# Reordering the cross-attention stage of a decoder layer on every engine, with three of four shared-expert chunks ahead of the routed experts

## The diff under test

Nothing of the computation changes. TensorE, VectorE, ScalarE and GpSimd get new lists for everything behind the self-attention:

- The norms of chunks 0 and 1 move into the last steps of the self-attention. The output projections of chunks 2 and 3 stand between the query projections of chunks 0 and 1.
- The units of chunks 0 and 1 stand between the query projections of chunks 2 and 3. The units of chunks 2 and 3 stand between the scores and values of chunks 0 and 1. The keys and values of the cross attention are copied, so that the third shared weight can be loaded earlier.
- The second-stage output projections, turns and router products of the later chunks stand between the steps of shared chunk 0. The choice and placement of the experts stand between the steps of shared chunk 1.
- Three shared chunks run ahead of the routed experts and one behind them. GpSimd adds the three shared outputs to the rows. The shared sums lie in two PSUM banks in place of four. All finishing of chunks 0 to 3 happens in the last shared chunk or behind it.

The diff, cut to its core (the helpers that are split into smaller ones, and ScalarE's list in the middle of the cross stage, are left out):

```diff
-FINISH = {(NCH - 2, 4 + part): (0, part) for part in range(TOPK + 2)}
-FINISH.update({(NCH - 1, 4 * n + part): (1 + n, part) for n in range(2) for part in range(TOPK + 2)})
+FINISH = {2: ((0, 0),), 3: ((0, 1), (0, 2)), 4: ((0, 3), (1, 0)), 5: ((1, 1), (1, 2)), 6: ((1, 3), (2, 0)), 7: ((2, 1), (2, 2))}
+COVER = NCH - 1
...
-            add_bias(0)
-            add_bias(1)
-            add_bias(2)
+            for n in range(NCH):
+                add_bias(n)
             scale_cross(0)
-            add_bias(3)
             scale_cross(1)
...
+            pool.wait_ge(scattered, 16 * TOPK * NT)
+            for n in range(COVER):
+                pool.wait_ge(acc_taken, 2 * (n + 1))
+                chunk = rows[:, TPC * n:TPC * (n + 1), :]
+                pool.tensor_tensor(chunk, chunk, shared[:, TPC * n:TPC * (n + 1), :], ALU.add).then_inc(final_step, 1)
...
+                        if isinstance(n, int) and n == NN - 1 and st == 9:
+                            norm(n1, 0)
+                            norm(n1, 1)
...
             self_attention(SELF, ss)
-            norm(n1, 0)
-            norm(n1, 1)
             take_turned(n1, 0)
             take_queries(0)
+            act.wait_ge(ss.values_done, SELF.slots + SELF.ns * NN)
+            act.dma_start(kv_copy, kv).then_inc(kv_in, 16)
+            norm(n1, 2)
             take_turned(n1, 1)
+            norm(n1, 3)
             take_queries(1)
-
             for c in range(CPB):
                 act.wait_ge(ss.o_stored[c], S_OUT * (NN + 1))
             for dst, src in ((sw1_s, sw1), (sw2_s, sw2)):
                 act.dma_start(dst, src.rearrange("(k p) n -> p k n", p=P)).then_inc(shared_w_in, 16)
-            take_cross_tops(0)
-            norm(n1, 2)
+            act.wait_ge(kv_in, 16)
+            act.wait_ge(k2_step, 1 + GH)
+            act.dma_start(sw3_s, sw3.rearrange("(k p) n -> p k n", p=P)).then_inc(shared_w_in, 16)
...
             norm(n2, 0)
+            for g in range(NG):
+                cross_exponentials(3, g)
+            norm(n2, 1)
+            take_turned(n2, 0, 4)
+            take_logits(0)
+            shared_silu(0, 0)
+            shared_silu(0, 1)
+            shared_silu(0, 2)
+            take_turned(n2, 1, 4)
+            take_logits(1)
+            norm(n2, 2)
+            shared_silu(0, 3)
+            shared_silu(0, 4)
+            norm(n2, 3)
+            shared_silu(0, 5)
+            take_turned(n2, 2, 4)
+            take_logits(2)
+            shared_silu(0, 6)
+            take_turned(n2, 3, 4)
+            take_logits(3)
+            act.wait_ge(logits_taken, NCH)
+            act.activation(scores, scores, ACT.Sigmoid).then_inc(scores_done, 1)
+            shared_silu(0, 7)
+            for n in range(1, COVER):
                 for h in range(FH // P):
+                    shared_silu(n, h)
...
-            act.wait_ge(acc_taken, 4 * NCH // 2)
+            act.wait_ge(acc_taken, 2 * COVER)
...
-            for n in range(NCH // 2, NCH):
-                shared_chunk(n)
+            for h in range(FH // P):
+                shared_silu(COVER, h)
+                for chunk, part in FINISH.get(h, ()):
+                    if part == TOPK:
+                        norm(n3, chunk)
             norm(n3, NCH - 1)
...
-            pe.wait_ge(n1.added, AHEAD * TPC)
+                mm.then_inc(logits_ready, 1)
+
+
             turn(n1, 0)
             pe.wait_ge(n1.turned_taken, KD)
             pe.wait_ge(ss.o_taken, 1 + CPB * NN)
-            project_queries(0)
+            for g in range(NG):
+                project_queries(0, g)
+            out_projection(n1, 2, wo_s, ss.o_stored[0], S_OUT * (NN + 1))
+            out_projection(n1, 3, wo_s, ss.o_stored[1], S_OUT * (NN + 1))
+            pe.wait_ge(n1.added, NT)
             turn(n1, 1)
             pe.wait_ge(n1.turned_taken, 2 * KD)
-            project_queries(1)
+            for g in range(NG):
+                project_queries(1, g)
+
+
             pe.wait_ge(ss.exp_done, 2 * SELF.ns * NN)
             pe.wait_ge(k2_step, 1 + GH)
-            cross_units(0)
-
-            out_projection(n1, 2, wo_s, ss.o_stored[2 % CPB], S_OUT * (NN + 1))
-
-            pe.wait_ge(cs.queries_taken, 2 * NG)
-            turn_cross_tops(0)
-            cross_units(1)
-            turn(n1, 2)
-            pe.wait_ge(n1.turned_taken, 3 * KD)
-
-            pe.wait_ge(cs.tops_taken, 1)
-            project_queries(2)
-
-            pe.wait_ge(cs.queries_taken, 3 * NG)
-            turn_cross_tops(1)
-
-            pe.wait_ge(cs.unit_taken, 2 * 2 * NG)
-            cross_attention(0)
-            out_projection(n1, 3, wo_s, ss.o_stored[3 % CPB], S_OUT * (NN + 1))
-
-            pe.wait_ge(cs.exp_done, 2 * NG)
-            cross_units(2)
-            turn(n1, 3)
-            pe.wait_ge(n1.turned_taken, 4 * KD)
-
-            pe.wait_ge(cs.tops_taken, 2)
-            pe.wait_ge(cs.o_taken, NG)
-            project_queries(3)
-
-            pe.wait_ge(cs.queries_taken, 4 * NG)
-            turn_cross_tops(2)
-
-            pe.wait_ge(cs.unit_taken, 3 * 2 * NG)
-            cross_attention(1)
-
-            pe.wait_ge(cs.exp_done, 2 * 2 * NG)
-            cross_units(3)
+            for n in range(CPB):
+                turn(n1, CPB + n)
+                pe.wait_ge(n1.turned_taken, KD * (CPB + n + 1))
+                if n:
+                    pe.wait_ge(cs.tops_taken, n)
+                for g in range(NG):
+                    project_queries(CPB + n, g)
+                    for v in range(2):
+                        cross_unit(n, g, v, 2 + 2 * v, 2)
+
+                pe.wait_ge(cs.queries_taken, NG * (CPB + n + 1))
+                turn_cross_tops(n)
+
+
+            pe.wait_ge(kv_in, 16)
+            for n in range(CPB):
+                pe.wait_ge(cs.top_rows_in[n], 16 * GH)
+                for g in range(NG):
+                    cross_scores(n, g)
+                    cross_unit(CPB + n, g, 0, 0, 1)
+                    if n or g:
+                        cross_values(*divmod(NG * n + g - 1, NG))
+                    cross_unit(CPB + n, g, 1, 0, 1)
+                    if n and g == 1:
+
+                        pe.wait_ge(cs.tops_taken, 2)
+                        turn_cross_tops(2)
+            cross_values(1, NG - 1)
+            pe.wait_ge(cs.unit_taken, 2 * NG * NCH)
             out_projection(n2, 0, wxo_s, oxT_in[0], X_OUT)
 
             pe.wait_ge(cs.tops_taken, 3)
             turn_cross_tops(3)
-
-            pe.wait_ge(cs.unit_taken, 4 * 2 * NG)
-            cross_attention(2)
-            turn(n2, 0)
-
-            pe.wait_ge(cs.tops_taken, 4)
+            for n in range(CPB, NCH):
+                pe.wait_ge(cs.top_rows_in[n], 16 * GH)
+                for g in range(NG):
+                    cross_scores(n, g)
+                    if g:
+                        cross_values(n, g - 1)
+                cross_values(n, NG - 1)
+                if n == CPB:
+                    out_projection(n2, 1, wxo_s, oxT_in[1], X_OUT)
+
+
+            pe.wait_ge(cs.exp_done, 2 * NG * NCH)
+            turn(n2, 0, 4)
             route(0)
...
+            def shared_step(n, h):
                 hs = FH // P
+                if h < hs:
+
+                    pe.wait_ge(hid_done, hs * n + max(0, h - 1))
+                    for w, ws in enumerate((sw1_s, sw2_s)):
+                        for k in range(KD):
+                            mm = pe.matmul(PS[:, 2 * (h % 2) + w, :], ws[:, k, h * P:(h + 1) * P],
+                                           feat_b[:, k, n * CH:(n + 1) * CH], start=(k == 0), stop=(k == KD - 1))
+                        mm.then_inc(hid_ready, 1)
+                if h:
+                    pe.wait_ge(hid_done, hs * n + h)
+                    if h == 1:
+                        pe.wait_ge(acc_taken, 2 * n)
+                    for u in range(TPC):
+
+                        mm = pe.matmul(PS[:, 6 + u // 2, u % 2 * D:(u % 2 + 1) * D], hidT[:, (h - 1) % 4, u * P:(u + 1) * P], sw3_s[:, h - 1, :],
+                                       start=(h == 1 and u % 2 == 0), stop=(h == hs), skip_group_check=True)
+                    mm.then_inc(down_done, 1)
+
+
+            pe.wait_ge(shared_w_in, 48)
+            pe.wait_ge(n2.added, 2 * TPC)
+            pe.wait_ge(cs.o_taken, NG * NCH)
+            pe.wait_ge(cs.tops_taken, NCH)
+            shared_step(0, 0)
+            shared_step(0, 1)
+
+            pe.wait_ge(logits_taken, 1)
+            out_projection(n2, 2, wxo_s, oxT_in[2], X_OUT, 4)
+            shared_step(0, 2)
+            pe.wait_ge(n2.added, 3 * TPC)
+            turn(n2, 1, 4)
+            route(1)
+            shared_step(0, 3)
+
+            pe.wait_ge(logits_taken, 2)
+            out_projection(n2, 3, wxo_s, oxT_in[3], X_OUT, 4)
+            shared_step(0, 4)
+            shared_step(0, 5)
+            pe.wait_ge(n2.added, NT)
+            turn(n2, 2, 4)
+            route(2)
+            shared_step(0, 6)
+
+            pe.wait_ge(logits_taken, 3)
```

(221 more changed lines are left out.)

274 lines of the change are left out of this document (101 added, 173 removed).

## What the kernel has to compute

```python
def attn(x):                       # gated queries, causal softmax, 16 heads
    q, k, v = split(x @ w_qkv); q = q * gate
    return softmax_causal(q @ k.T / 4) @ v @ w_out
def xattn(q, ctx):                 # 77 keys and values per sequence, masked
    return softmax((q @ Wq.T + bq) @ (ctx @ Wk.T + bk).T / 4) @ (ctx @ Wv.T + bv) @ Wo.T + bo
def ffn(x):                        # one shared expert (H=1024), 16 routed (RH=256), top 2
    shared = silu(x @ sw1) * (x @ sw2) @ sw3
    scores = sigmoid(x @ router_w); top_idx = top2(scores + expert_bias)
    gates = scores at top_idx, 0 elsewhere
    return shared + sum_e gates[:, e] * (silu(x @ w1[e]) * (x @ w2[e]) @ w3[e])
x = layernorm(x + attn(x)); x = layernorm(x + xattn(x, ctx)); x = layernorm(x + ffn(x))
```

## The kernel as it stood

| | |
|---|---|
| median of 3 runs | 898.98 us (898.07 to 900.15) |
| the profiled execution's own time | 899.18 us |
| its span | 897.4 us, granted TensorE clock 0.928 |
| TensorE matmuls busy | 784.0 us, 87% of the span |
| VectorE, ScalarE, GpSimd busy | 464.9, 304.7, 173.2 us |
| chain that ended last, by engine | PE 70%, DVE 15%, issue 6%, ACT 3%, DMA 3% |

### Profiler output for the unedited kernel

The page is one execution under the profiler, slowest core; times in us unless marked ns, Lnnn a source line. Parts: engine busy times, 40 slices in busy tenths (PEclk is TensorE's granted clock), DMA queues, the critical chain, the costliest instruction groups (busy, mean ns, idle before and its releaser), DMA issues.

```text
span 897.4 us, 12771 instructions
## 1 busy us (share of the span) xinstructions
PE 784.0 (87%) x3844; PEld 409.3 (46%) x3877; DVE 464.9 (52%) x972; ACT 304.7 (34%) x469; POOL 173.2 (19%) x201
## 2 busy tenths in 40 slices
PE   5967699999999996978788676799999999989996
PEld 2633233333333332452524435455656666655553
DVE  2647698888889934151525334531123334331556
ACT  1522245665566565205053230211112222211221
POOL 4424022213112222110100010175000000007600
PEclk8989699999999998988889778799999999999998
DMA  8465805533542022110000129722012222213301
GB/s 275 146 141 144 162 7 114 114 76 57 112 97 59 13 46 47 55 41 7 19 8 19 24 64 349 230 101 88 0 41 89 82 88 87 88 64 100 111 24 47
DMA packets 79295, 77.17 MB, mean 86 GB/s; under 512 B 33470, under 2 KB 71179, under 8 KB 77707
## 3 DMA queue, kind: packets, MB, share of 16 engines
q1 hardware_dynamic: 70716, 61.80, 26.3%
q0 software_dynamic: 3072, 8.39, 3.0%
q10 hardware_dynamic: 5464, 6.45, 2.5%
HBM read 47.05 MB, written 25.03 MB: 80 GB/s over the span
## 4 chain that ended last, share of the span: by engine, by line
PE 70%; DVE 15%; issue 6%; ACT 3%; DMA 3%; POOL 1%; SPq 1%; DVEq 0%; another core or an unknown queue 0%; ACTq 0%; POOLq 0%
PE PS L1209 12%; PE PS L1251 9%; DVE tops L1383 7%; PE PS L940 6%; PE PS L1219 6%; PE PS L927 5%; PE PS L1270 5%; PE PS L881 4%; PE PS L1055 4%; PE PS L899 4%; PE PS L1088 3%; PE PS L1098 2%; PE PS L1072 2%; PE PS L1025 2%; PE PS L1116 2%
## 5 line engine op out<-in xcount | busy, mean ns | idle before, releaser
L1383 DVE TENSOR_REDUCE tops<-PS 128x1 f32<-128x512 f32 (+3 forms) x304 | 180.8, 650 | 27.6 <-PE PS L885 14.2
L733 ACT ACTIVATE region_r<-PS 128x1024 f32<-128x1024 f32 (+2 forms) x192 | 145.2, 809 | 104.3 <-PE PS L927 103.9
L881 PE MATMUL PS<-region_r 96*128 96x128 bf16 (+3 forms) x576 | 111.5, 284 | 14.1 <-DVE tops L1383 12.8
L1209 PE MATMUL PS<-feat_b,region_s 128*128 128x512 f32 (+1 forms) x256 | 118.2, 608 | 0.8 <-DVE region_m L1725 0.8
L927 PE MATMUL PS<-region_r 128*128 128x512 bf16 (+3 forms) x374 | 87.3, 329 | 6.9 <-DMA region_r<-region_r 4.5
L881 PEld LDWEIGHTS PS<-region_r 96*128 96x128 bf16 x576 | 44.3, 99 | 98.6 <-DVE tops L1383 79.8
L1251 PE MATMUL PS<-region_r,region_m 128*128 x188 | 88.7, 594 | 0.5 <-ACT region_m L824 0.4
L940 PE MATMUL PS<-region_r 128*32 128x512 f32 (+3 forms) x768 | 81.9, 500 | 7.4 <-DVE region_s L1450 6.3
L609 POOL TENSOR_SCALAR_AFFINE_SELECT region_r<-region_r 128x512 f32<-128x512 f32 x64 | 40.8, 637 | 180.9 <-ACT region_r L733 180.9
L1209 PEld LDWEIGHTS PS<-feat_b,region_s 128*128 128x128 f32 x256 | 50.0, 196 | 52.1 <-issue 50.5
L1673 DVE TENSOR_TENSOR region_w<-region_m,PS 128x512 f32<-128x512 f32 x32 | 21.9, 687 | 99.8 <-PE PS L1209 99.8
(11 more groups left out here) (142 smaller groups left out, 926.9 us busy)
## 6 DMA issues: line engine op xcount, KB each, us to landing
region_r<-in_rw_dram SPq DMA_DIRECT2D x12, 1024.0 KB, 12.0
slots_x_d<-ntop SPq DMA_DIRECT2D x8, 768.0 KB, 4.5
region_m<-slots_x_d SPq DMA_DIRECT2D x47, 128.0 KB, 2.0
slots_y_d<-region_m SPq DMA_DIRECT2D x47, 128.0 KB, 1.7
q_parts_d<-region_m SPq DMA_DIRECT2D x8, 384.0 KB, 2.6
k_parts_d<-region_m SPq DMA_DIRECT2D x8, 384.0 KB, 2.6
region_r<-q_parts_d SPq DMA_DIRECT2D x8, 384.0 KB, 5.0
region_r<-k_parts_d SPq DMA_DIRECT2D x8, 384.0 KB, 7.4
```

The lines of the kernel that those rows point to most:

```text
L733: act.activation(probs[:, st % A.slots, 2 * hp:2 * hp + 2, q0:CH], PS[:, 2 + 2 * hp:4 + 2 * hp, q0:CH], ACT.Exp, scale=SCALE).then_inc(s.e ...
L881: mm = pe.matmul(bank[:, a * w:(a + 1) * w], q_st[0:STACK, p, h0 + a, i * P:(i + 1) * P], k_st[0:STACK, p, h0 + a, k0:k0 + w], start=(a == ...
L1209: mm = pe.matmul(PS[:, 2 * (h % 2) + w, :], ws[:, k, h * P:(h + 1) * P], feat_b[:, k, bass.ds(n * CH, CH)], start=(k == 0), stop=(k == KD ...
L1383: v.tensor_reduce(tops[:, h0:h0 + nh, i, kc], PS[:, banks[k % len(banks)], 0:nh * w].rearrange("p (a w) -> p a w", a=nh), AX.X, ALU.max).t ...
```

## Forecast, written ahead of the run

The prediction took TensorE to bound the kernel, though not where the change acts, and summed 899 - 30 (idle time) - 14 (clock) + 5 (longer end) = 860 us, with a range of 843 to 878 us.

## On the chip

Change in run time: -6.1%.

The kernel after took 844.52 us (median of 4 runs, 842.62 to 845.35) beside 899.57 us for the kernel before in the same comparison. The ratio is 0.9387 with a 95% interval of 0.9366 to 0.9408: it is 6.1% faster. The predicted 860 us (843 to 878) had the direction right and holds the measured time, 1.5 us above the lower end of its range; it foresaw 39 of the 55 us.

A forecast was written before the change was run, and what follows sets the result against it.

The forecast's parts named there:

- TensorE is idle for 52.5 of 227 us here, and 30 us of that will go: Cross stage and routing, 350 to 577 us: independent matmuls fill waits; 22 of 52.5 us idle stay, 30 us go.
- the forecast's stretch: Cross stage and routing of the kernel before, from 350 to 577 us, with TensorE's matmuls busy for 174.5 of 227 us.
- fewer pauses raise the clock from 0.83 to 0.90, worth 14 us: Cross stage and routing: a clock of about 0.90 shortens the 174.5 us of matmuls by some 8%, 14 us.
- the shared chunks only change places and cost the same: Shared chunks around the routed experts: three before and one behind cost the same, so no time gained or lost.
- the end gets 5 us longer: Behind the last hidden step: two expert additions of 1.66 us and a norm of 1.4 us; 5 us added.
- the clock term: Cross stage and routing: clock rises from about 0.83 to about 0.90, shortening matmuls by 14 us.

## Afterwards

### Why the prediction was right, and which term was too small

**The main cause.** The new order filled pauses of TensorE in the cross stage and the routing, and the engine's clock stayed up because of it. The kernel took 844.5 us in place of 899.6. From the end of the self-attention to the end of the second shared chunk the time fell from 307.9 to 242.5 us. Of these 65.4 us, 30.4 are idle time and 34.9 are the same matmuls at a higher granted clock, 0.97 in place of 0.86. That the second part is the clock's, and that the clock follows the pauses, is shown by a run: the kernel before, in its old order, with 84 matmuls of no use put into its pauses, took 869.2 us against 901.7 us (ratio 0.9645), and its real matmuls in this stretch took 217 to 220 us (the lower figure counts overlaps with the added ones to those), where the new order needs 217.5 and the old one 252.4. On the same chip the new order had a ratio of 0.9355. So the clock alone, bought without any reordering, gives a little over half of the gain (3.6% of 6.5%).

The granted clock gives nearly the same size. In this part of the kernel before it stood at its half level, 0.50, in 13 stretches of 3 to 10 us; in the kernel after in three. Their sums, before and after (us, then busy us by engine):

```profile
sum 85.32, PE 78.22 PEld 46.87 DVE 21.11 ACT 17.91 POOL 13.15; mean PE 6.02 PEld 3.60 DVE 1.62 ACT 1.38 POOL 1.01
```

```profile
sum 13.66, PE 13.55 PEld 4.53 DVE 0.97 ACT 4.90 POOL 0.62; mean PE 4.52 PEld 1.51 DVE 0.32 ACT 1.63 POOL 0.21
```

TensorE was busy at half clock for 78.2 us before and 13.5 us after. If all of its work there takes half as long at full clock, which is an estimate, 32.3 us go; 34.9 were measured.

**The step that TensorE is idle for 52.5 of 227 us here, and 30 us of that will go.** Right in size and cause. From the end of the self-attention to the end of the second shared chunk, which is a little more than the forecast's stretch, 30.4 of 55.4 us went. As foreseen, what stayed is limited by VectorE and ScalarE: in the merged attention the units wait 0.4 us in several groups for VectorE's reduction, an output projection still waits 2.4 us for VectorE, and the first exponentials of chunks 2 and 3 still cost pauses of 1.2 and 2.4 us.

**The step that fewer pauses raise the clock from 0.83 to 0.90, worth 14 us.** The mechanism was right and the size was not: it was worth 35 us. This is the mis-sized term of the sum, 21 us too small. The clock came to 0.98 in the cross stage and not to 0.90. The half level had not been spread over all the time, but came in stretches of 3 to 10 us, each of which began in a pause of 1.6 to 5.7 us or up to 3 us behind one. The eight matmul records of a values product took 1.9 us in such a stretch and 1.06 us outside of it. With most of the long pauses gone, nearly all of these stretches went; there was no reason to expect that half of them stay. From the kernel before this could have been estimated: a mean clock of 0.82 over 175 us of matmuls gives 18%, 31 us, and the 78.2 us of matmul time inside the half-level stretches give 39 us. The first figure is low because the mean over time also counts pauses, and most of these stood at the full level. In the Trainium skill the page "TensorE: Matmul & The Clock Gate" says in the section "What's actually happening" that the throttled state is the default and that activity releases it; by that rule, what the new order has to do is only to keep the engine active, and the run with idle matmuls agrees.

**The part inside shared chunk 0.** With the second-stage projections, turns and router products of chunks 1 to 3 taken out again and put ahead of the shared steps, the kernel took 861.5 us. The same matmuls took 18.6 us longer, 7.4 us of idle time and 11.2 us of lower clock (0.82 against 0.95). The rest of the gain, some 34 to 38 us if the parts add up, lies in the merged cross stage and in the routing between shared steps; these two were not separated by a run.

**The step that the shared chunks only change places and cost the same.** Right for the matmuls: the stretch from the end of the second shared chunk to the last matmul took 229.9 us in place of 230.9. But the third chunk ahead is needed. With two ahead and the rest of the new order kept, TensorE waited 28.9 us for the scattered rows and the kernel took 867.7 us. The choice of experts now lies inside shared chunk 1, so the 32 scatters start later in the shared work, with 15.5 us of chunk 1 left; they take 41 us, and chunk 2 covers the rest of them.

**The step that the end gets 5 us longer.** It was 7.1 us (8.8 to 15.9), and 7.1 us shorter again when two shared chunks in place of one stood behind the routed experts. Two expert additions for the last chunk (3.4 us) and the earlier chunk's norm (1.4 us) were counted; left out was that VectorE then waits 2.3 us for the last gather, since one shared chunk (40.9 us) is only as long as the 32 gathers. VectorE and ScalarE at the end of the kernel after:

```profile
825.45 0.30 ACT L736 ACTIVATE std<-mean_var,eps_s 128x4 f32<-128x4 f32 x1 [3.78 <-DVEq L1459]
827.69 3.38 DVE L1849 SCALAR_TENSOR_TENSOR rows<-region_r,gates,rows 128x256 f32<-128x256 f32 x8 [2.33 <-DMA region_r<-slots_y_d,slots_u]
...
831.20 1.38 DVE L1477 TENSOR_SCALAR rows<-rows,mean_var,rstd 128x256 f32<-128x256 f32 x4
832.49 1.41 DVE L1877 TENSOR_TENSOR rows<-PS,rows 128x256 f32<-128x256 f32 x4
```

**What was not foreseen.** The norms that moved into the last steps of the self-attention take ScalarE away from its exponentials: two table loads of 1.28 us and the square roots. TensorE waits 2.5 us for it and ends the self-attention 2.7 us later. ScalarE in the kernel after:

```profile
342.79 1.28 ACT L736 ACT_TABLE_LOAD   x1
344.09 0.48 ACT L736 ACTIVATE std<-mean_var,eps_s 128x4 f32<-128x4 f32 x2
344.59 1.28 ACT L745 ACT_TABLE_LOAD   x1
345.88 2.87 ACT L745 ACTIVATE region_r<-PS 128x1024 f32<-128x1024 f32 x3
```

The delay is paid back, since the first turn of the cross stage starts at 352.5 us and not at 355.5. The Trainium skill, page "ScalarE: Activation LUTs", section "What ACT_TABLE_LOAD costs", gives about 1283 ns for such a load; the trace agrees.

Laid out by stretches, the two spans are joined by 897.4 - 30.4 - 34.9 + 2.7 + 7.1 - 1.0 = 840.9 us, for a measured span of 840.8 us. The forecast's sum had 30, 14 and 5 in place of 30.4, 34.9 and 7.1, and nothing for the other two. That the measured time still lay within the range, by 1.5 us, is owed to the width of the range and not to the clock term.

### What to carry to other kernels

Count a pause of TensorE twice: once as idle time, and once for the matmuls behind it, which here ran at half clock for 3 to 10 us. Where a stretch shows a mean granted clock well under 1, look for the windows at half level and add up TensorE's busy time in them: half of it is what full clock can give (39 us here), and most of it came when the pauses went. If a stretch can't be reordered, idle matmuls in its pauses are a cheap test of how much is clock, and here they brought a gain of 3.6% by themselves. When work moves behind the last matmul, look at what VectorE will wait for there, not only at what it executes.

### What the runs showed of the hardware that was not expected

- Pauses of a few microseconds were enough to lower the clock: from 350 to 580 us the kernel before had one pause of 5.7 us, fourteen of 1.5 to 3.3 us and none of the others over 1.2 us, and its mean granted clock was 0.82. With 84 idle matmuls in them it was 0.98. Not each of them lowered it: behind the pause of 1.8 us at 388 us the clock stayed full for 6 us more, and in the kernel after it stayed full behind pauses of 1.6 and 2.45 us and fell behind the second of two pauses of 2.4 us with 3 us of matmuls between them.
- In the block of second-stage projections, turns and router products the clock also fell where hardly a pause was left. With the 84 idle matmuls all three remaining half-level stretches (10.2 us in all) begin at the end of a router product that follows a turn (L1126 below), or within 1 us behind it, and so do two of the three in the kernel after, with pauses of 0.74 us inside the block. Whether these short pauses or the work of the block lower the clock was not separated by a run. A projection behind it took 5.3 us in place of 3.6 us at full clock:

```profile
479.72 2.86 PE L1051 MATMUL PS<-region_w 128*128 128x256 f32 x12
482.87 1.74 PE L1006 MATMUL PS<-idf,rows 128*128 128x128 f32 x8 [0.29 <-DVE rows L1536]
484.44 0.60 PE L1051 MATMUL PS<-region_w 128*128 128x256 f32 x2
485.44 2.01 PE L1126 MATMUL PS<-router_s,feat_b 128*128 128x16 f32 x16 [0.40 <-ACT feat_b L751]
487.29 5.31 PE L899 MATMUL PS<-region_w,feat_a 128*128 128x256 f32 x16
```

- A long pause cost no more clock behind it than a short one: behind the pause of 28.9 us, with two shared chunks ahead of the routed experts, the granted clock was 0.79 over the next 14 us, which is half level for 6 us and full level after that.
- Indirect transfers issued by GpSimd (128 rows of 1 KB each) started every 1.25 to 1.27 us, 0.96 us of it busy, in scatter and gather alike: 32 of them take 41 us.
